# Score maxima of a graph attention layer: the second mask of three heads in eight taken off by GpSimd instead of a TensorE pass

### Which function is being tuned?

```python
Q = relu(x @ query_kernel + query_bias)[row]
K = relu(x @ key_kernel + key_bias)[col]
att = jnp.sum(Qh * Kh, axis=-1)              # one score for each edge and head
smax = segment_max(att, row)                 # the stage here
sexp = exp(att - smax[seg]); alpha = sexp / segment_sum(sexp, seg)[seg]
```

### What was edited?

In heads 1, 3 and 7 of each round the pass that takes the second mask off the high half is left out. GpSimd subtracts the mask from the rectified gap instead, in place, before VectorE adds the high half: (b + mask) + (rise - mask) is the same sum. There are three rise buffers instead of two; two are plain tiles and the third is the padding of the count matrix. Their room comes from the queries, of which one buffer is left: six heads in a tile, two in the memory of the identity matrix, which GpSimd writes anew at the end. The buffer is loaded in two halves of four heads, each as soon as its heads of the block before have been used. TensorE's order is moved: the low half of item n+1 now comes before the high half of item n.

```diff
--- before.py
+++ after.py
@@ -1269,14 +1269,18 @@
         tail = m.spare[:, HH * PAIRS:HH * PAIRS + 2 * P]
         minus = tail[:, 0:P]
         mx = [tail[:, P + 64 * i:P + 64 * i + 4 * HH].bitcast(F32).rearrange("p (h k) -> p h k", h=HH) for i in range(2)]
-        q = [sb2(f"q{i}", [KS, HH, P], BF16) for i in range(2)]
+        HQ = HH // 2
+        early = sb2("q", [KS, HH - 2, P], BF16)
+        late = m.ident[0:KS, :].bitcast(BF16).rearrange("p (h n) -> p h n", h=2)
+        query = lambda h: early[:, h, :] if h < HH - 2 else late[:, h - (HH - 2), :]
         far_b = [sb2(f"far_b{i}", [P, PW], BF16) for i in range(2)]
         far_gap = [sb2(f"far_gap{i}", [P, PW], BF16) for i in range(2)]
-        rise_a = sb2("rise", [P, PW], F32)
+        rises = [sb2(f"rise{i}", [P, PW], F32) for i in range(2)]
         pads = m.at[:, :, NP:ND].bitcast(F32)
+        LOWERED = (1, 3, 7)
         sem = lambda name: c2.enter_context(nc.semaphore("max_" + name))
-        half_scored, scored, risen, maxed, far_a_made, far_b_made, far_gap_made, ready = \
-            (sem(n) for n in "half_scored scored risen maxed far_a_made far_b_made far_gap_made ready".split())
+        half_scored, scored, risen, lowered, maxed, far_a_made, far_b_made, far_gap_made, ready, ident_clear = \
+            (sem(n) for n in "half_scored scored risen lowered maxed far_a_made far_b_made far_gap_made ready ident_clear".split())
         q_loaded = [sem(f"q_loaded{i}") for i in range(2)]
         NKG = 5
         keys_loaded = [sem(f"keys_loaded{i}") for i in range(NKG)]
@@ -1287,10 +1291,13 @@
         NALL = NR * HH
 
         def rise(n, w):
-            return rise_a[:, 0:w] if n % 2 == 0 else pads[:, 0:w // 32, :]
+            return pads[:, 0:w // 32, :] if n % 3 == 2 else rises[n % 3][:, 0:w]
 
         def shaped(n, a):
-            return a if n % 2 == 0 else a.rearrange("p (b n) -> p b n", n=32)
+            return a.rearrange("p (b n) -> p b n", n=32) if n % 3 == 2 else a
+
+        def lowered_by(n):
+            return n // HH * len(LOWERED) + sum(h <= n % HH for h in LOWERED)
 
         def width(r):
             lo, hi = PARTS[r % NPT]
@@ -1319,19 +1326,20 @@
 
         @block.sync
         def _(sp):
-            def load(b, slot):
-                if b >= 2:
-                    sp.wait_ge(scored, NPT * HH * (b - 1))
-                sp.dma_start(q[slot][:, :, :], qs[0:KS, :, b * P:(b + 1) * P]).then_inc(q_loaded[slot], 16)
+            def load(b, z):
+                if b:
+                    sp.wait_ge(scored, NPT * HH * (b - 1) + HH * (NPT - 1) + HQ * (z + 1))
+                for h, n, to in ((0, HQ, early[:, 0:HQ, :]),) if z == 0 else ((HQ, HQ - 2, early[:, HQ:, :]), (HH - 2, 2, late)):
+                    sp.dma_start(to, qs[0:KS, h:h + n, b * P:(b + 1) * P]).then_inc(q_loaded[z], 16)
 
             load(0, 0)
-            for h in range(HH):
-                load_keys(sp, 0, h)
-            load(1, 1)
-            for h in range(HH):
-                load_keys(sp, 1, h)
-            for b in range(2, SB):
-                load(b, b % 2)
+            load(0, 1)
+            for part in range(NPT):
+                for h in range(HH):
+                    load_keys(sp, part, h)
+            for b in range(1, SB):
+                load(b, 0)
+                load(b, 1)
 
         @block.tensor
         def _(pe):
@@ -1339,18 +1347,19 @@
                 return [(c, min(512, w - c)) for c in range(0, w, 512)]
 
             pe.wait_ge(ready, 1)
-            for n in range(NALL):
+            def low(n):
                 r, h = n // HH, n % HH
                 b = r // NPT
                 lo, w = width(r)
-                if r % NPT == 0 and h == 0:
-                    pe.wait_ge(q_loaded[b % 2], 16 * (b // 2 + 1))
+                if r % NPT == 0 and h % HQ == 0:
+                    z = h // HQ
+                    pe.wait_ge(q_loaded[z], 16 * (z + 1) * (b + 1))
                 if b == 0:
                     pe.wait_ge(keys_loaded[key_group(r, h)], 16 * key_loads(key_group(r, h)))
                 if n >= 2:
                     pe.wait_ge(risen, n - 1)
                 for c, k in columns(w):
-                    nc.tensor.matmul(lows[n % 2][:, c:c + k], q[b % 2][:, h, :], kk[h][:, 0, lo + c:lo + c + k],
+                    nc.tensor.matmul(lows[n % 2][:, c:c + k], query(h), kk[h][:, 0, lo + c:lo + c + k],
                                      start=True, stop=False)
                 if h == 0:
                     pe.wait_ge(far_gap_made, r + 1)
@@ -1358,15 +1367,27 @@
                     last = nc.tensor.matmul(lows[n % 2][:, c:c + k], minus, far_gap[r % 2][:, c:c + k],
                                             start=False, stop=True)
                 last.then_inc(half_scored, 1)
+
+            def high(n):
+                r, h = n // HH, n % HH
+                lo, w = width(r)
+                masked = h not in LOWERED
                 if n >= 2:
                     pe.wait_ge(maxed, n - 1)
                 for c, k in columns(w):
-                    nc.tensor.matmul(highs[n % 2][:, c:c + k], q[b % 2][:, h, :], kk[h][:, 1, lo + c:lo + c + k],
-                                     start=True, stop=False)
-                for c, k in columns(w):
-                    last = nc.tensor.matmul(highs[n % 2][:, c:c + k], minus, far_b[r % 2][:, c:c + k],
-                                            start=False, stop=True)
+                    last = nc.tensor.matmul(highs[n % 2][:, c:c + k], query(h), kk[h][:, 1, lo + c:lo + c + k],
+                                            start=True, stop=not masked)
+                if masked:
+                    for c, k in columns(w):
+                        last = nc.tensor.matmul(highs[n % 2][:, c:c + k], minus, far_b[r % 2][:, c:c + k],
+                                                start=False, stop=True)
                 last.then_inc(scored, 1)
+
+            low(0)
+            for n in range(1, NALL):
+                low(n)
+                high(n - 1)
+            high(NALL - 1)
 
         @block.scalar
         def _(act):
@@ -1388,25 +1409,44 @@
                 r, h = n // HH, n % HH
                 lo, w = width(r)
                 act.wait_ge(half_scored, n + 1)
-                if n >= 2:
-                    act.wait_ge(maxed, n - 1)
+                if n >= 3:
+                    act.wait_ge(maxed, n - 2)
                 nc.scalar.activation(rise(n, w), shaped(n, lows[n % 2][:, 0:w]), ACT.Relu).then_inc(risen, 1)
                 if r + 1 < NR:
                     pieces = mask_pieces((r + 1) % NPT)
                     if h == 0 and r:
                         act.wait_ge(scored, HH * r)
                         act.wait_ge(far_gap_made, r)
+                        act.wait_ge(lowered, len(LOWERED) * r)
                     if h < 2 * len(pieces):
                         mask(r + 1, h // len(pieces), *pieces[h % len(pieces)])
 
         @block.gpsimd
         def _(pool):
-            for r in range(NR):
+            def gap(r):
                 lo, w = width(r)
                 pool.wait_ge(far_a_made, r + 1)
                 pool.wait_ge(far_b_made, r + 1)
                 pool.tensor_tensor(far_gap[r % 2][:, 0:w], far_gap[r % 2][:, 0:w], far_b[r % 2][:, 0:w], op=ALU.subtract)\
                     .then_inc(far_gap_made, 1)
+
+            def lower(r, h):
+                n, (lo, w) = r * HH + h, width(r)
+                pool.wait_ge(risen, n + 1)
+                pool.tensor_tensor(rise(n, w), rise(n, w), shaped(n, far_b[r % 2][:, 0:w]), op=ALU.subtract).then_inc(lowered, 1)
+
+            gap(0)
+            for r in range(NR):
+                for h in LOWERED[:-1]:
+                    lower(r, h)
+                if r + 1 < NR:
+                    gap(r + 1)
+                lower(r, LOWERED[-1])
+            pool.wait_ge(scored, NALL)
+            pool.memset(m.ident[:, :], 0.0).then_inc(ident_clear, 1)
+            pool.wait_ge(ident_clear, 1)
+            pool.affine_select(out=m.ident[:, :], in_=m.ident[:, :], compare_op=ALU.not_equal, fill=1.0,
+                               base=0, pattern=[[-1, P]], channel_multiplier=1)
             pool.wait_ge(maxed, NALL)
             pool.memset(m.at[:, :, NP:ND], 0.0)
 
@@ -1422,7 +1462,10 @@
                 r, h = n // HH, n % HH
                 b, part = r // NPT, r % NPT
                 lo, w = width(r)
-                v.wait_ge(risen, n + 1)
+                if h in LOWERED:
+                    v.wait_ge(lowered, lowered_by(n))
+                else:
+                    v.wait_ge(risen, n + 1)
                 v.wait_ge(scored, n + 1)
                 v.tensor_tensor_reduce(out=rise(n, w), in0=shaped(n, highs[n % 2][:, 0:w]), in1=rise(n, w), scale=1.0, scalar=0.0,
                                        op0=ALU.add, op1=ALU.max, accum_out=mx[b % 2][:, h, part:part + 1]).then_inc(maxed, 1)
```

### What did one profiled run look like?

The page is one execution under the profiler, slowest core; times in us unless marked ns, Lnnn a source line. Parts: engine busy times, 40 slices in busy tenths (PEclk is TensorE's granted clock), DMA queues, the critical chain, the costliest instruction groups (busy, mean ns, idle before and its releaser), DMA issues. The chain is left out here.

```text
span 2252.7 us, 40377 instructions
## 1 busy us (share of the span) xinstructions
PE 2001.0 (89%) x13171; PEld 980.8 (44%) x13172; DVE 1747.2 (78%) x2466; ACT 1487.4 (66%) x2155; POOL 473.2 (21%) x488
## 2 busy tenths in 40 slices
PE   4888888998599999999989798888888896999998
PEld 3555554666355555555532222222222221454545
DVE  7999994898477777777779999999999997542222
ACT  4998884665587788888878787878878785100000
POOL 3554452111011111111110202049202011310000
PEclk9999999999799999999989999999999999999999
DMA  0000002566600000000044444444444442100000
GB/s 23 0 0 0 0 0 81 174 233 227 176 8 12 8 12 8 12 9 11 8 109 117 113 120 113 121 113 117 113 117 113 117 113 68 28 1 1 1 10 20
DMA packets 278738, 147.76 MB, mean 66 GB/s; under 512 B 175251, under 2 KB 274345, under 8 KB 278594
## 3 DMA queue, kind: packets, MB, share of 16 engines
q1 hardware_dynamic: 276108, 144.60, 23.0%
q10 hardware_dynamic: 2486, 1.26, 0.2%
HBM read 103.40 MB, written 42.38 MB: 65 GB/s over the span
## 5 line engine op out<-in xcount | busy, mean ns | idle before, releaser
L1675 DVE SCALAR_TENSOR_TENSOR counts<-counts,att_a 128x1792 f32<-128x1792 f32 x263 | 530.6, 2063 | 24.6 <-ACT counts L1646 24.6
L1646 ACT ACTIVATE counts<-ps 128x896 f32<-128x896 f32 x526 | 453.8, 915 | 107.2 <-PE ps L1573 106.1
L1573 PE MATMUL ps<-att_q,att_k 99*128 99x448 bf16 x1400 | 337.2, 365 | 27.2 <-issue 24.6
L1582 PE MATMUL ps<-counts,att_v 128*32 128x448 f32 x2104 | 258.0, 563 | 40.9 <-DVE counts L1675 12.2
L499 ACT ACTIVATE counts<-ps 128x899 f32 x261 | 246.6, 945 | 42.3 <-PE ps L446 41.4
L1573 PEld LDWEIGHTS ps<-att_q,att_k 99*128 99x128 bf16 x1400 | 110.1, 99 | 355.9 <-issue 166.4
L1427 DVE CUSTOM_DVE_ANT_1 counts<-ps,counts 128x768 f32<-128x768 f32 (+1 forms) x200 | 194.9, 974 | 77.1 <-ACT counts L1393 71.7
L1427 DVE CUSTOM_DVE_ANT_0 max_rise<-ps,max_rise 128x768 f32<-128x768 f32 (+1 forms) x200 | 194.8, 974 | 75.0 <-ACT max_rise L1393 64.8
L619 PE MATMUL ps<-counts 128*128 128x512 bf16 (+1 forms) x1050 | 207.7, 359 | 18.4 <-DVE counts L687 18.4
L638 ACT ACTIVATE ch_aggt<-ps 128x512 f32<-128x512 f32 (+1 forms) x21 | 11.6, 552 | 300.1 <-PE ps L619 300.1
L442 PE MATMUL ps<-hot 128*128 128x192 bf16 (+1 forms) x523 | 159.0, 322 | 56.5 <-ACT hot L502 47.3
(11 more groups left out here) (235 smaller groups left out, 3227.8 us busy)
## 6 DMA issues: line engine op xcount, KB each, us to landing
att_k<-keys SPq DMA_DIRECT2D x175, 198.0 KB
att_v<-values SPq DMA_DIRECT2D x175, 128.0 KB
counts_turned<-counts SPq DMA_DIRECT2D x25, 784.0 KB, 4.9
att_a<-counts_turned SPq DMA_DIRECT2D x175, 112.0 KB
max_q<-queries SPq DMA_DIRECT2D x25, 192.0 KB, 3.0
att_q<-queries SPq DMA_DIRECT2D x24, 173.2 KB
queries<-fl_cuts SPq DMA_DIRECT2D x24, 128.0 KB
keys<-fl_cuts SPq DMA_DIRECT2D x24, 128.0 KB
```

Source lines behind the costliest of these rows:

```text
L1573: last = nc.tensor.matmul(m.bank[2 * (n % NS) + z][:, 0:CW], k[i][:, 2 * h + z, :], q[:, 2 * h + z, :], start=True, stop=True)
L1582: last = nc.tensor.matmul(m.bank[2 * NS + d % 2][VW * z:VW * (z + 1), 0:CW], vv[d // 2 % DG][:, head, :], quad[(2 * SB * c + d) % NQ][:, z ...
L1646: nc.scalar.activation(e[n % NE][:, :, :], m.ps[:, 2 * (n % NS):2 * (n % NS) + 2, 0:CW], ACT.Exp).then_inc(exped, 1)
L1675: v.scalar_tensor_tensor(w, w, FINITE, a[i % DG][:, :].unsqueeze(1).to_broadcast([P, 4, CW]), op0=ALU.min, op1=ALU.mult).then_inc(weighed, 1)
```

### What were the times without the change?

| what | value |
|---|---|
| time, median of 3 runs | 2254.03 us (2253.2 to 2254.8) |
| the profiled execution's own time | 2254.46 us, span 2252.7 us |
| TensorE busy over the span | 2001.0 us (89%) |
| VectorE | 1747.2 us (78%) |
| ScalarE | 1487.4 us (66%) |
| GpSimd | 473.2 us (21%) |
| mean granted TensorE clock | 0.963 |

### What was expected?

TensorE was taken to bound the stage; of 49 us for saved passes about half was expected, the chain giving 10 to 30 us, with 2 us allowed for query loads: 26 us less, 2228 us, range 2208 to 2250.

### What happened to the run time?

The kernel now needs 0.86% more time.

The changed kernel takes 2273.07 us (2269.87 to 2278.18, four runs), beside 2253.61 us for the kernel before on the same chip: the ratio is 1.0086, interval 1.0067 to 1.0105. It is 19.5 us slower. Its profiled span is 2271.8 us, against 2252.7 us.

The account below looks back on a forecast made before the run.

Parts of the forecast that it names:

- the chain of waits: Waits between engines in the score maxima stage: a round of 10.1 to 10.5 us instead of 10.7, gaining 10 to 30 us.
- the query buffer: Single buffer reloaded behind half a round, 3.9 us; a load lands in 3.0 us, two issue in turn; 2 us allowed.
- TensorE bounds the stage: Score maxima stage: TensorE busy all the time, items 1.30 us apart; 150 saved passes of 0.33 us give 49 us.
- The chain over four items: From maximum to maximum through TensorE, ScalarE, GpSimd and VectorE: 5.2 to 5.4 plus 4.9 to 5.1 us a round.
- GpSimd is not full: GpSimd's work per round in the score maxima stage: three times 1.9 plus 1.7, 7.4 us.
- GpSimd's duration: One subtraction in a lowered head, 768 columns, float with bf16: 1.7 to 1.9 us.
- The slow case named in the forecast: GpSimd's operation takes 2.4 us or more beside VectorE: round 11.4 us, time about 2290 us; chance of slower 0.10.

### Why was the prediction wrong?

**What was forecast, and the outcome.** The time was to fall by about 26 us to 2228 us, with a gain of 10 to 30 us from the chain of waits, more where parts of it overlap, at most 49 us (150 saved passes of 0.33 us), and 2 us off for the query buffer. The 26 us were chosen between these and are the result of no single sum. The time rose by 19.5 us to 2273.07 us, outside the range of 2208 to 2250. The direction was wrong.

**The main cause.** The change put a wait ahead of ScalarE's first mask piece in each round, for GpSimd's last subtraction of the round before. That subtraction (head 7) starts as soon as ScalarE has rectified head 7, takes 1.6 to 1.7 us and ends 1.2 to 1.3 us after ScalarE has begun to rectify head 0, which takes 0.8 us. ScalarE waited 25.4 us for it over the stage. Each time this delayed head 1, which goes through GpSimd itself, and head 3 behind it, since ScalarE works without a pause from there on. With the one wait moved to the first piece of the second mask, which is the only tile of the two that those subtractions read, the kernel took 2245.70 us: 27.4 us less than the changed one and 8 us less than before, ratio 0.9961 (0.9948 to 0.9975). Without that wait the change is a gain, of 0.4%.

**TensorE bounds the stage: right.** It was busy all the time, items 1.30 us apart. With the subtractions left out and the passes away the kernel took 2215.08 us. The saved passes are worth 38.7 us, where 150 x 0.33 = 49 us was the upper bound of the sum. The 800 wide rounds reach TensorE's own time (9.87 us for 29 passes of 0.34), the 768 wide ones stay 0.27 us over theirs, 25 x 0.27 = 7 us. In the trace of that kernel TensorE waits some 0.4 us for GpSimd's gap subtraction where a 768 wide round goes over into an 800 wide one (21 times, 9.4 us in all, between 620 and 1100 us), which is the likely cause; no run removed that wait.

**The chain over four items: right in kind, and incomplete.** The forecast followed the maximum of item n-2, the high half of n, the low half of n+2, ScalarE, GpSimd, VectorE, and made a round of 10.1 to 10.5 us from it. With the wait moved rounds take 9.91 us (768 wide) and 10.80 us (800 wide), 10.36 in the mean. That the mean lies in the forecast range is in part luck: one width lies below it and the other above. The changed kernel had 10.60 and 11.38, 10.99 in the mean. The half of the chain from the maximum of head 3 to that of head 7 was forecast at 5.2 to 5.4 us and measured 5.10 and 5.28 us in the changed kernel. The half from head 7 to head 3 of the next round was forecast at 4.9 to 5.1 us and measured 5.53 and 6.08 us, and 4.83 and 5.49 us with the wait moved. The failed step is that the list of links was closed too early: it held the way of the data (from the buffer of the rectified gap to GpSimd to VectorE) and gave no time to the release of the second mask's tile, which ScalarE may write anew only when GpSimd has read it. The line that sets this wait was in the diff.

**GpSimd is not full, so it is no limit: true, and beside the point.** It was busy for 60 of 100 us. The gap subtraction, which it makes ahead of head 7's, did not hold that one up either: from the fifth round on GpSimd always stood idle for 0.4 us or more between the two. Head 7's subtraction was late all the same, because it starts only behind ScalarE's rectification and takes 1.6 to 1.7 us itself. An engine that is 60% busy can still deliver late.

**GpSimd's duration: too long.** Forecast 1.7 to 1.9 us for float with bf16, scaled from a 512-element instruction of 1.27 us in another stage; measured 1.67 in the mean (1.64 for 768 columns, 1.70 for 800), like the bf16 form of the same widths. This was to the favour of the change, and did not decide it. The slow case named in the forecast, an operation of 2.4 us beside VectorE, did not occur, so the kernel became slower in another way than the one named. VectorE's instruction took 972 ns with GpSimd 60% busy and 974 before. The Trainium skill, "GPSIMD Engine Reference", section 3.1 Elementwise, has about 2.6 cycles per element for a two-input operation on this engine; by an estimate from it, at the 1.2 GHz of that section, 768 elements take 1.66 us beside the 1.64 us that the trace has for this width. The two widths measured here (384 and 768 columns) differ by 1.9 ns a column, where 2.6 cycles at 1.2 GHz would be 2.2 ns.

**The mask pieces on ScalarE: left out of the chain.** Ahead of the lowered heads 1 and 3 ScalarE makes a piece of the next masks. In the 800 wide rounds that is a piece of 512 columns, and the next rectification starts 1.4 us after the one before instead of 1.1 to 1.2 us. These are the rounds that keep 10.80 us with the wait moved, where the others fall to 9.91. In the trace ScalarE is busy there without a pause from the mask piece behind head 0 to the rectification of head 4, and head 3's subtraction waits for it. This is read from the trace; no run took the pieces away. These rounds are the main reason why the gain with the wait moved is 8 us and not the 26 us forecast: they are 0.03 us shorter than in the kernel before, the 768 wide ones 0.60 us.

**The query buffer: right that it costs little, and even the 2 us allowed were too much.** The forecast gave a reload "some six passes or 3.9 us", which does not add up (six passes of 0.33 us are 2.0 us), but nothing hung on it. A half lands in 2.0 us; with no head lowered and everything else of the change kept the kernel took 2253.72 us, the same as before (ratio 0.9999, 0.9989 to 1.0009).

**How the parts add up.** From 2253.8 us: the passes away, 38.7 less (2215.1); the subtractions through GpSimd in the chain, 30.6 more (2245.7); the wait ahead of the masks, 27.4 more (2273.1). What the wait alone would cost without the chain was not tried. With the subtraction on half of the columns, 0.91 us each, the wait in place, the kernel took 2218.49 us: both ways through GpSimd then cost next to nothing.

### What carries over to other kernels?

When an engine gets a new step in a pipeline, list for each tile that it reads not only who waits for its result, but who waits for it to let the tile go, and read at what point of that engine's queue the wait stands; a wait ahead of the first of several steps is to be moved ahead of the step that needs it. Busy shares say nothing of this: compare the length of each loop of waits with the work of the engine that bounds the stage. An intermediate step that is short enough can be almost free, and a longer one can cost far more than in proportion: here 0.91 us a subtraction cost 3.4 us in all, not clear of the noise, and 1.67 us cost 58 us with the same waits in place, or 30.6 us with the one wait moved.

### What did the runs show of the hardware?

GpSimd's subtraction of a bf16 tile from a float tile took 0.91 us for 384 columns and 1.64 for 768, as long as its bf16 form (1.64): the element type of the operands made no difference, and the difference of the two widths is 1.9 ns a column with some 0.2 us besides. It took as long on the plain tiles as on the padding of the count matrix, read in pieces of 32 elements (1644 and 1637 ns for 768 columns, 1703 and 1695 for 800).

VectorE's sum and maximum, with one operand in PSUM and one in SBUF, and GpSimd's two-input subtractions did not slow each other: 974 ns with GpSimd 16% busy, 972 with 60%. The Trainium skill, "SBUF — State Buffer", section "SBUF: two separate sides", says of the port pair shared by the two engines that VectorE's operations in a two-port mode or with two inputs in SBUF contend for it; this instruction has one such input, and the trace agrees.
